# Transposing the first normalised input inside the edge-counting stage of a four-layer graph network

## The chip, the cores and the metric

The kernel is one program on one core of a Trainium2 chip. The metric is the time of one execution on the device in microseconds (us), and lower is better. Engines are named as in the profile: PE is TensorE's matmul side (PEld its weight loads), DVE is VectorE, ACT is ScalarE, POOL is GpSimd, SP is SyncE, which here only issues transfers. L769 is line 769 of the kernel before. Semaphores are counters that an engine raises when an instruction is done and that another waits on.

## The reference

Four graph layers run one after the other on 512 nodes with 512 features and 8704 edges. Each takes `h = relu(layernorm(x))`, applies a layer and adds the result to x. The first is an attention layer over a dense mask made from the edge list:

```python
h = jnp.maximum(_layernorm(x, axis=-1), 0.0)
q = (x @ Wq + bq).reshape(N, H, HEAD)        # x is h here; k and v in the same way
scores = jnp.einsum('nhd,mhd->nhm', q, k) / np.sqrt(HEAD)
adj = jnp.zeros((N, N)).at[edge_index[0], edge_index[1]].set(1.0)
scores = jnp.where(adj[:, None, :] == 0, -1000000000.0, scores)
attn = jax.nn.softmax(scores, axis=1)
```

What matters here is the beginning: from the edge list the matrix of edge counts (512 by 512) and the sums of edge attributes, from x the first h, and from h the twelve 128-row tiles of q, k and v. Everything else (attention, the feed-forward part and the layers 2 to 4) follows behind and is the same before and after.

## The kernel before

**Counting stage.** The 8704 edges are 68 tiles of 128, in 17 quads of four tiles. For each tile DVE writes two one-hot matrices and the low part of the edge attributes (`oh_src` L1214, `oh_cnt` L1216, `e_split` L1219), ACT the high part of the attributes (`high_parts`, L514), and PE makes four matmuls: two count products into a pair of PSUM banks (L764), the sums of attributes into bank 4 (L767), and the transposed attributes into bank 5 or 7 (L769), which ACT copies out two tiles at a time (`take_pair`, L519). The last of the four raises `counted`. The one-hot buffers and `e_split` are four tiles deep, so DVE and ACT can be that much ahead of PE, and PE waits with each pair of tiles until the bank it writes is taken (`ea_evac`). The counts are summed in three groups of quads (0 to 4, 5 to 10, 11 to 16). At the end of a group PE closes its banks (L749) and ACT copies them out (`take_group`, L532), for the second group after quad 12.

**Beside it.** DVE makes the layer-norm statistics of x in quads 1 to 4, ACT writes h (`relu_norm`, L486, four instructions) ahead of quad 11, POOL writes the high parts of the weights of q, k and v (`high_qkv`, L361: of q and k in the counting stage, of v after the last tile), and DVE the low parts (`low_qkv`, L1225: those of q behind each of the quads 11 to 14).

**Between counting and projections.** Every product of the projections is made of three: high by high, high by low and low by high. So PE needs the transposed h as a high part (`hT_hi`) and a low part (`hT0_lo`). After the last tile PE transposes the four row tiles of h (16 small matmuls, L729) in turn into banks 6 and 7, ACT writes the rounded copy (`take_hT`, L492), DVE subtracts that from the bank (`low_hT`, L1252), and only then may the next but one transpose write the bank. `hT0_lo` lies over the one-hot buffers, so it can't be written before the last tile is counted. PE starts its first projection when all four low parts are there (`hT_low`).

**Projections.** `project_in(n)` makes tile n of the twelve (n = 0 to 3 for q, 4 to 7 for k, 8 to 11 for v) with 12 products of 128x512 (L741, L742, L743) into bank 6 or 7 in turn, and DVE takes each out (`take(n)`, L1265 for q, L1267 for k). Between the takes DVE works off a fixed list: the low parts of the weights of k, the digits of the counts (L1272 to L1297, into `CT`), the low parts of the weights of v, the mask and the degrees. The attention scores start behind take(7).

Of the kernel before, what the change touches and what calls it, by code (L numbers as in the profile page):

```python
# [6 lines left out]
def gnn_stack_kernel(nc, ins, out):  # L7
# [20 lines left out]
    P = 128  # L28
# [19 lines left out]
    with ctx:  # L48
# [423 lines left out]
        def _(eng):  # L472
# [56 lines left out]
            def take_group(g, to):  # L529
                eng.wait_ge(s["counts"], g + 1)  # L530
                for t in range(2):
                    eng.activation(to[:, t, :], bank[2 * (g % 2) + t][:, :], ACT.Copy).then_inc(s["ct_taken"], 1)  # L532

            def quads(a, b):
                with eng.Fori(a, b) as i:
                    high_parts(i, 0)
                    take_pair(i - 1, 1)
                    high_parts(i, 1)
                    take_pair(i, 0)

            for (a, b), loaded in zip(EA_PARTS[1:], (s["ea_in1"], s["ea_in2"], s["ea_in3"])):
                eng.wait_ge(loaded, 16)
                if a == 1:
                    quads(a, b)
                else:
                    quads(a, a + 2)
                    take_group((a == 11) * 1, sums_ab[:, 2 * (a == 11):2 * (a == 11) + 2, :])
                    quads(a + 2, b)
                for t in range(NT):
                    if a == 1:  # L550
                        inverse_deviation(LN_IN0, t)
                    if a == 5:
                        relu_norm(LN_IN0, t, 0, s["h_ready"])
            take_pair(QUADS - 1, 1)

            for t in range(NT):
                take_hT(0, t, bank[6:8], hT_hi)

# [166 lines left out]
        def _(eng):  # L725
# [48 lines left out]
            for g, (a, b) in enumerate(GROUPS):  # L774
                if g:
                    need(eng, s["ct_taken"], 2 * (g - 1))
                    for t in range(2):
                        clear(bank[2 * (g % 2) + t][:, :])
                with eng.Fori(max(a, 1), b) as i:
                    for q in range(4):  # L780
                        if q % 2 == 0:
                            eng.wait_ge(s["ea_evac"], 2 * i - 1 + q // 2)
                        count(4 * i + q, q, g)
                for t in range(2):
                    mm = close(bank[2 * (g % 2) + t][:, :])
                if g == len(GROUPS) - 1:
                    mm = close(bank[4][:, :])
                mm.then_inc(s["counts"], 1)
# [7 lines left out]

            eng.wait_ge(s["idx_taken"], 4)
            eng.wait_ge(s["ea_evac"], 2 * QUADS)
            for t in range(NT):
                if t >= 2:  # L800
                    eng.wait_ge(s["hT_low"], t - 1)
                transpose_h(0, t, bank[6:8])


            def project_in(n):
# [5 lines left out]
                at = slice(t * P, (t + 1) * P)  # L811
                for c in range(NT):
                    w, x = (qkv_hi[j][:, c, :], qkv_lo[j][:, c, :]), (hT_hi[:, c, :], hT0_lo[:, c, :])
# [3 lines left out]

            eng.wait_ge(s["hT_low"], NT)
            for n in range(NT + 2):
# [349 lines left out]
        def _(eng):  # L1169
# [77 lines left out]

            def low_hT(t):

                at = slice(t * P, (t + 1) * P)  # L1250
                eng.wait_ge(s["hT_taken"], t + 1)
                eng.tensor_tensor(hT0_lo[:, :, at], bank[6 + t % 2].rearrange("p (c n) -> p c n", n=P),  # L1252
                                  hT_hi[:, :, at].bitcast(f32), ALU.subtract).then_inc(s["hT_low"], 1)

            for t in range(NT):
                low_hT(t)

# [365 lines left out]
```

## Times and profile before

| | |
|---|---|
| time, median of 3 runs | 805.03 us (804.56 to 807.37) |
| the profiled execution's own time | 808.34 us |
| its span in the profile | 806.6 us |
| PE busy in the span | 752.0 us (93%) |
| DVE busy | 611.0 us (76%) |
| ACT busy | 425.8 us (53%) |
| mean granted clock of PE, of full speed | 0.966 |

The span goes from the first to the last instruction that the profile records. A number of microseconds that is found in the trace is taken off the median as it is. A row of the timeline has its start, its duration, engine, line, operation, what it writes and reads, and, in square brackets, how long the engine had been idle and what ended that. An instruction's duration holds its start-up and its tail, which overlap with its neighbours: the distance of two starts is what one costs in a row of many.

### The profile page before, as it was taken

The numbers are of one execution on the slowest core, as the hardware profiler recorded it, in microseconds if no ns is written. First come the engines' busy times: TensorE is split into PE (matmuls) and PEld (weight loads), VectorE is DVE, ScalarE is ACT, GpSimd is POOL, SyncE is SP. The second block draws the span as 40 slices with busy tenths as digits, with TensorE's granted clock in tenths as the row PEclk, the third lists the DMA queues.
The fourth block names the chain that finished last, engine by engine and source line by source line (L and its number), as shares of the span: only waits on it lengthen the run. The fifth ranks groups of instructions, "written<-read, shape, count | busy, mean of one in ns | idle before, by whom it ended". The sixth has DMA issues, their size and how long they took to land.

```text
span 806.6 us, 13093 instructions
## 1 busy us (share of the span) xinstructions
PE 752.0 (93%) x3677; PEld 561.7 (70%) x3678; DVE 611.0 (76%) x1117; ACT 425.8 (53%) x841; POOL 285.3 (35%) x296
## 2 busy tenths in 40 slices
PE   6898888899899997999999999999999999779996
PEld 4666776563357445888888888888888744647774
DVE  7988778997546517899999999999999726545567
ACT  3443112341442206887888888878888524542340
POOL 2411301001230067666666666656650002262120
PEclk9999999999999998999999999999999999569999
DMA  9621405004100368876755555555560200000001
GB/s 239 212 93 65 139 1 193 16 1 144 27 0 1 130 163 209 193 179 165 174 117 123 117 123 123 122 113 121 123 120 7 79 1 20 1 1 1 0 0 52
DMA packets 41770, 74.83 MB, mean 93 GB/s; under 512 B 12771, under 2 KB 17275, under 8 KB 41358
## 3 DMA queue, kind: packets, MB, share of 16 engines
q0 software_dynamic: 18448, 46.33, 25.3%
q1 hardware_dynamic: 23294, 28.13, 11.1%
q8 instruction: 16, 0.26, 0.1%
q14 instruction: 12, 0.10, 0.0%
HBM read 66.85 MB, written 7.60 MB: 92 GB/s over the span
## 4 chain that ended last, share of the span: by engine, by line
PE 76%; DVE 14%; issue 3%; ACT 3%; POOL 1%; DMA 1%; DVEq 0%; ACTq 0%; SPq 0%; POOLq 0%
PE banks L735 9%; PE banks L1011 8%; PE banks L999 8%; PE banks L1000 8%; PE banks L998 8%; PE banks L741 4%; PE banks L742 4%; PE banks L743 4%; PE banks L976 4%; PE banks L764 2%; PE banks L1017 2%; PE banks L993 2%; PE banks L981 2%; PE banks L982 2%; DVE smx L1325 2%
## 5 line engine op out<-in xcount | busy, mean ns | idle before, releaser
L414 POOL DMA_INDIRECT WA<-dst_table,idx_now x68 | 114.0, 1676 | 20.7 <-issue 20.7
L999 PE MATMUL banks<-w_lo,h_hi 128*128 128x512 f32 x272 | 108.2, 398 | 0.0
L1000 PE MATMUL banks<-w_hi,h_lo 128*128 128x512 f32 x272 | 108.0, 397 | 0.0
L998 PE MATMUL banks<-w_hi,h_hi 128*128 128x512 f32 x272 | 107.7, 396 | 0.0
L405 POOL DMA_INDIRECT WA<-src_table,idx_now x68 | 72.8, 1070 | 36.7 <-POOL idx_now L401 26.3
L1011 PEld LDWEIGHTS banks<-oh,mB 128*128 128x128 f32 x600 | 77.4, 192 | 7.5 <-issue 1.5
L1011 PE MATMUL banks<-oh,mB 128*128 x600 | 74.2, 269 | 0.9 <-issue 0.9
L1462 DVE SCALAR_TENSOR_TENSOR mB<-uB,banks 128x512 f32<-128x512 f32 x68 | 46.8, 688 | 23.5 <-ACT uB L636 22.7
L634 ACT ACTIVATE uB<-uB 128x512 f32<-128x512 f32 x68 | 43.0, 633 | 33.2 <-DVE uB L1484 32.8
L1000 PEld LDWEIGHTS banks<-w_hi,h_lo 128*128 128x128 f32 x272 | 51.7, 190 | 12.0
L999 PEld LDWEIGHTS banks<-w_lo,h_hi 128*128 128x128 f32 x272 | 51.5, 189 | 11.8
L764 PE MATMUL banks<-oh_cnt,oh_src 128*128 128x512 f32 x136 | 49.9, 449 | 8.9 <-DVE oh_cnt L1216 8.7
L998 PEld LDWEIGHTS banks<-w_hi,h_hi 128*128 128x128 f32 x272 | 51.6, 190 | 9.3
L631 ACT ACTIVATE eA<-banks 128x512 f32<-128x512 f32 x66 | 39.5, 599 | 26.0 <-PE banks L982 25.1
L400 POOL COPY idx_now<-src_i 128x2 int32 (+1 forms) x34 | 13.9, 410 | 107.5 <-PE banks L982 52.7
L1484 DVE SCALAR_TENSOR_TENSOR uB<-eB 128x512 f32<-128x512 f32 x68 | 47.4, 698 | 2.3
L1458 DVE SCALAR_TENSOR_TENSOR uA<-eA 128x512 f32<-128x512 f32 x66 | 45.8, 693 | 3.6
L1477 DVE SCALAR_TENSOR_TENSOR mA<-uA,banks 128x512 f32<-128x512 f32 x66 | 45.3, 686 | 2.4 <-ACT uA L647 2.1
L976 PE MATMUL banks<-ident,WA 128*128 128x128 f32 x272 | 41.8, 277 | 5.3 <-DMA WA<-dst_table,idx_now 3.9
L1471 DVE TENSOR_TENSOR h_lo<-mA,h_hi 128x512 fp32r<-128x512 f32 x66 | 45.2, 685 | 0.0
L479 ACT ACTIVATE lnv<-bn_mv,eps_c 128x1 f32<-128x1 f32 x40 | 11.7, 292 | 62.6 <-DVE bn_mv L1188 62.6
L636 ACT ACTIVATE uB<-uB 128x512 f32<-128x512 f32 x68 | 43.0, 633 | 2.2
(274 smaller groups left out, 1802.0 us busy)
## 6 DMA issues: line engine op xcount, KB each, us to landing
WA<-in_L_gnn_W SPq DMA_DIRECT2D x6, 1024.0 KB, 6.9
eaT<-eaT_dram SPq DMA_DIRECT2D x34, 128.0 KB, 2.3
WA<-in_L_gnn_W POOLq DMA_DIRECT2D x4, 1024.0 KB, 10.5
eaT_dram<-eaT_out SPq DMA_DIRECT2D x3, 1280.0 KB, 4.5
WA<-in_L_gnn_Ws SPq DMA_DIRECT2D x3, 1024.0 KB, 5.6
WA<-in_edge_attr SPq DMA_DIRECT2D x2, 768.0 KB, 10.3
WA<-src_table,idx_now POOLq DMA_INDIRECT x68, 3.5
WA<-dst_table,idx_now POOLq DMA_INDIRECT x68, 4.8
```

The costliest lines, as they stand in the source:

```text
L405: eng.indirect_dma_start(out=G[:, 2 * k + j, :], out_offset=None, in_=src_table, in_offset=bass.IndirectOffsetOnAxis(ap=idx_now[:, k, j:j ...
L414: eng.indirect_dma_start(out=G[:, 2 * k + j, :], out_offset=None, in_=dst_table, in_offset=bass.IndirectOffsetOnAxis(ap=idx_now[:, k, 2 + ...
L735: mm = eng.matmul(to, a, b, start=(j == 0), stop=(j == len(lhs) - 1))
L764: eng.matmul(bank[2 * (g % 2) + t][:, :], oh_src[:, q, t * P:(t + 1) * P], oh_cnt[:, q, :], start=first, stop=False, skip_group_check=True)
L976: eng.matmul(bank[p][:, (2 * c + j) * P:(2 * c + j + 1) * P], G[:, 2 * g + j, f], ident[:, :], is_transpose=True, start=(c == 0 and j == 0 ...
L998: eng.matmul(to, hi, w2_hi[:, c, :], start=False, stop=False)
L999: eng.matmul(to, hi, w2_lo[:, c, :], start=False, stop=False)
L1000: mm = eng.matmul(to, lo, w2_hi[:, c, :], start=False, stop=(c == NT - 1))
L1011: eng.matmul(bank[4 + t][:, ws(w)], mB[:, q, t * P:(t + 1) * P], oh[:, q, ws(w)], start=False, stop=False, skip_group_check=True)
L1458: eng.scalar_tensor_tensor(uA[:, p, :], eA[:, p, :], 2.0, eA[:, p, :], ALU.add, ALU.mult).then_inc(s["sqA"], 1)
L1462: eng.scalar_tensor_tensor(mB[:, q, :], uB[:, p, :], 1.0, bank[2 + p][:, :], ALU.subtract, ALU.mult, reverse0=True).then_inc(s["mishB"], 1)
L1484: eng.scalar_tensor_tensor(uB[:, 1 - p, :], eB[:, 1 - p, :], 2.0, eB[:, 1 - p, :], ALU.add, ALU.mult).then_inc(s["sqB"], 1)
```

## The change

The transposes of h move into the counting stage, four in front of each of the quads 12 to 15, always into bank 6, which the counting does not use. ACT copies each result twice: as it is into `CT` (not in use before the digits of the counts) and rounded into `hT_hi`. ACT's and PE's loops over the quads are partly written out for that. The low parts are made after the last tile as before, but from `CT` in SBUF and by chunks of features instead of row tiles. The first projection issues its eight products with the high part of h first and the four with the low part behind, each of which waits only for its own chunk.

```diff
@@ ACT
+            def quad(i, t=None):
+                high_parts(i, 0)
+                take_pair(i - 1, 1)
+                high_parts(i, 1)
+                if t is not None:
+                    eng.wait_ge(s["hT_ready"], t + 1)
+                    turned = bank[6].rearrange("p (c n) -> p c n", n=P)
+                    eng.activation(CT[:, :, t * P:(t + 1) * P], turned, ACT.Copy)
+                    eng.activation(hT_hi[:, :, t * P:(t + 1) * P], turned, ACT.Copy).then_inc(s["hT_taken"], 1)
+                take_pair(i, 0)
...
-                    quads(a, a + 2)
-                    take_group((a == 11) * 1, sums_ab[:, 2 * (a == 11):2 * (a == 11) + 2, :])
-                    quads(a + 2, b)
+                    quads(a, a + 1)
+                    if a == 5:
+                        quads(a + 1, a + 2)
+                        take_group(0, sums_ab[:, 0:2, :])
+                    else:
+                        quad(a + 1, 0)
+                        take_group(1, sums_ab[:, 2:4, :])
+                        for t in range(1, NT):
+                            quad(a + 1 + t, t)
+                    quads(a + 2 if a == 5 else a + 1 + NT, b)
...
-            for t in range(NT):
-                take_hT(0, t, bank[6:8], hT_hi)
@@ PE
+                if g == len(GROUPS) - 1:
+                    count_quad(a)
+                    eng.wait_ge(s["idx_taken"], 4)
+                    for t in range(NT):
+                        eng.wait_ge(s["h_ready"], t + 1)
+                        need(eng, s["hT_taken"], t)
+                        transposes(h, t, bank[6]).then_inc(s["hT_ready"], 1)
+                        count_quad(a + 1 + t)
+                    a += 1 + NT
+                with eng.Fori(max(a, 1), b) as i:
+                    count_quad(i)
...
-            eng.wait_ge(s["idx_taken"], 4)
             eng.wait_ge(s["ea_evac"], 2 * QUADS)
-            for t in range(NT):
-                if t >= 2:
-                    eng.wait_ge(s["hT_low"], t - 1)
-                transpose_h(0, t, bank[6:8])
+            eng.wait_ge(s["hT_taken"], NT)
...
-                for c in range(NT):
+                if n == 0:
+                    for c in range(NT):
+                        for w in (qkv_hi[j], qkv_lo[j]):
+                            eng.matmul(bank[6], w[:, c, at], hT_hi[:, c, :], start=(c == 0 and w is qkv_hi[j]), stop=False)
+                    for c in range(NT):
+                        eng.wait_ge(s["hT_low"], c + 1)
+                        mm = eng.matmul(bank[6], qkv_hi[j][:, c, at], hT0_lo[:, c, :], start=False, stop=(c == NT - 1))
+                for c in range(NT) if n else ():
...
-            eng.wait_ge(s["hT_low"], NT)
             for n in range(NT + 2):
                 project_in(n)
@@ DVE
-            def low_hT(t):
-
-                at = slice(t * P, (t + 1) * P)
-                eng.wait_ge(s["hT_taken"], t + 1)
-                eng.tensor_tensor(hT0_lo[:, :, at], bank[6 + t % 2].rearrange("p (c n) -> p c n", n=P),
-                                  hT_hi[:, :, at].bitcast(f32), ALU.subtract).then_inc(s["hT_low"], 1)
-
-            for t in range(NT):
-                low_hT(t)
+            eng.wait_ge(s["hT_taken"], NT)
+            eng.wait_ge(s["counted"], T)
+            for c in range(NT):
+                eng.tensor_tensor(hT0_lo[:, c, :], CT[:, c, :], hT_hi[:, c, :].bitcast(f32), ALU.subtract
+                                  ).then_inc(s["hT_low"], 1)
```

Names in the rows of the order below: `banks` are the PSUM banks, `hT_lo` is `hT0_lo`, `WA_r` holds the split weights, `zrow` is the row of zeros with which banks are closed. First PE from the last tile of the counting into the first projection, before:

```order
L764 MATMUL banks<-oh_cnt,oh_src 128x512 x2
L767 MATMUL banks<-oh_cnt,e_split 128x512
L769 MATMUL banks<-ident_r,e_split 128x128
L779 REGISTER_ALU
L779 COMPARE_AND_BRANCH
L749 MATMUL banks<-zrow 128x512 x3
L729 MATMUL banks<-ident,h 128x128 x16
L741 MATMUL banks<-hT_hi,WA_r 128x512
L742 MATMUL banks<-hT_lo,WA_r 128x512
L743 MATMUL banks<-hT_hi,WA_r 128x512
```

The same place on PE after the change:

```order
L776 MATMUL banks<-oh_cnt,oh_src 128x512 x2
L779 MATMUL banks<-oh_cnt,e_split 128x512
L781 MATMUL banks<-ident_r,e_split 128x128
L806 REGISTER_ALU
L806 COMPARE_AND_BRANCH
L761 MATMUL banks<-zrow 128x512 x3
L835 MATMUL banks<-hT_hi,WA_r 128x512 x8
L838 MATMUL banks<-hT_lo,WA_r 128x512 x4
```

The 16 transposes are gone from between the closing and the first projection, and that projection now reads `hT_lo` only in its last four products. PE again, in front of quad 13, after the change:

```order
L781 MATMUL banks<-ident_r,e_split 128x128
L741 MATMUL banks<-ident,h 128x128 x4
L776 MATMUL banks<-oh_cnt,oh_src 128x512 x2
L779 MATMUL banks<-oh_cnt,e_split 128x512
L781 MATMUL banks<-ident_r,e_split 128x128
```

Four of them stand between two tiles there, and so in front of quads 12, 14 and 15. Last ACT, in quad 12 and at the beginning of quad 13, after the change (before, the same instructions stood there without the two of lines 541 and 542):

```order
L514 ACTIVATE e_split<-WA 128x64 x2
L519 ACTIVATE eaT_out<-banks 128x256
L514 ACTIVATE e_split<-WA 128x64 x2
L541 ACTIVATE CT<-banks 128x4x128
L542 ACTIVATE hT_hi<-banks 128x4x128
L519 ACTIVATE eaT_out<-banks 128x256
L532 ACTIVATE sums_ab<-banks 128x512 x2
L514 ACTIVATE e_split<-WA 128x64 x2
```

What moved on ACT: four copies from behind the last tile, and four new ones, stand in pairs ahead of the first `take_pair` of quads 12 to 15.

## Rows read from the trace of the kernel before

**Rows 1.** Busy time by stretch: us, busy (instructions) by engine, PE clock, DMA.

```profile
53.50:79.40 25.90, 22.73 (x97) 17.25 (x96) 23.55 (x74) 10.81 (x40) 3.71 (x4) 0.93 0.13 53
79.40:84.90 5.50, 3.11 (x22) 1.91 (x20) 2.64 (x5) 3.45 (x7) 5.07 (x10) 1.00 0.49 177
...
98.90:111.30 12.40, 10.25 (x55) 8.10 (x53) 12.18 (x18) 0.41 (x2) 0.00 (x0) 1.00 0.00 0
```

**Rows 2.** Timeline of all engines from the last counted tile to the first projection.

```profile
79.25 0.23 PE L769 MATMUL banks<-ident_r,e_split 128*128 128x128 f32 x1
...
79.41 0.82 PE L749 MATMUL banks<-zrow 1*128 1x512 bf16 x3
...
79.54 2.29 POOL L361 CAST WA_r<-WA 128x512 fp32r<-128x512 f32 x4 [15.51 <-PE banks L769]
...
80.15 1.09 PE L729 MATMUL banks<-ident,h 128*128 128x128 f32 x8
80.85 1.08 ACT L492 ACTIVATE hT_hi<-banks 128x512 fp32r<-128x512 f32 x2 [0.95 <-PE banks L729]
81.48 1.29 DVE L1252 TENSOR_TENSOR hT_lo<-banks,hT_hi 128x512 fp32r<-128x512 f32 x2 [3.02 <-ACT hT_hi L492]
...
83.55 1.29 DVE L1252 TENSOR_TENSOR hT_lo<-banks,hT_hi 128x512 fp32r<-128x512 f32 x2 [0.78 <-ACT hT_hi L492]
...
84.89 0.50 PE L741 MATMUL banks<-hT_hi,WA_r 128*128 128x512 f32 x1 [1.41 <-DVE hT_lo L1252]
...
85.23 0.40 PE L742 MATMUL banks<-hT_lo,WA_r 128*128 128x512 f32 x1
```

**Rows 3.** Timeline of PE: the first product of the second projection.

```profile
87.76 0.39 PE L741 MATMUL banks<-hT_hi,WA_r 128*128 128x512 f32 x1
```

**Rows 4.** Timeline of DVE behind the low parts: takes of projections 0, 1, 2 and 4.

```profile
84.76 2.49 DVE L1225 TENSOR_TENSOR WA_r<-WA,WA_r 128x512 fp32r<-128x512 f32 x4
88.04 0.75 DVE L1265 TENSOR_SCALAR qT<-banks,bcol 128x512 f32<-128x512 f32 x1 [0.80 <-PE banks L743]
...
90.71 0.75 DVE L1265 TENSOR_SCALAR qT<-banks,bcol 128x512 f32<-128x512 f32 x1 [0.78 <-PE banks L743]
...
93.46 0.75 DVE L1265 TENSOR_SCALAR qT<-banks,bcol 128x512 f32<-128x512 f32 x1 [0.86 <-PE banks L743]
...
98.95 0.75 DVE L1267 TENSOR_SCALAR kT<-banks,bcol 128x512 f32<-128x512 f32 x1 [0.36 <-PE banks L743]
```

**Rows 5.** Timeline of PE at the border of quads 13 and 14.

```profile
67.79 0.22 PE L769 MATMUL banks<-ident_r,e_split 128*128 128x128 f32 x1
68.47 0.69 PE L764 MATMUL banks<-oh_cnt,oh_src 128*128 128x512 f32 x2 [0.46 <-DVE oh_cnt L1216]
...
69.33 0.70 PE L764 MATMUL banks<-oh_cnt,oh_src 128*128 128x512 f32 x2
```

**Rows 6.** Timeline of ACT: the splits for quad 13, and take_pair(15, 0).

```profile
63.11 0.41 ACT L514 ACTIVATE e_split<-WA 128x64 fp32r x2
...
74.47 0.38 ACT L519 ACTIVATE eaT_out<-banks 128x256 f32 x1 [1.64 <-PE banks L769]
```

**Rows 7.** Timeline of DVE: the second one-hot of tile 52, quad 13's first.

```profile
63.46 0.85 DVE L1216 TENSOR_SCALAR oh_cnt<-iota_n,dst_f 128x512 fp32r<-128x512 f32 x1
```

**Rows 8.** Line L1225: its 12 instructions, ns min/median/max, first and last start.

```profile
L1225 DVE TENSOR_TENSOR WA_r<-WA,WA_r x12: 678/683/685, 57.6 to 103.7; 128x512 fp32r<-128x512 f32 x12
```

**Rows 9.** Timeline of POOL and DVE around one cast in the counting stage.

```profile
57.61 0.68 DVE L1225 TENSOR_TENSOR WA_r<-WA,WA_r 128x512 fp32r<-128x512 f32 x1
...
57.86 0.91 POOL L361 CAST WA_r<-WA 128x512 fp32r<-128x512 f32 x1 [13.67 <-PE banks L769]
```

**Rows 10.** Timeline of DVE: the stall ahead of quad 11.

```profile
54.91 0.23 DVE L1219 TENSOR_TENSOR e_split<-WA,e_split 128x64 fp32r<-128x64 f32 x1 [2.21 <-ACT e_split L514]
```

**Rows 11.** Busy time by stretch behind that stall, columns as in rows 1.

```profile
55.00:59.00 4.00, 3.56 (x10) 2.75 (x11) 4.00 (x13) 1.42 (x7) 0.91 (x1) 0.60 0.00 0
```

**Rows 12.** Transfers issued between 79 and 85: KB each, us to landing.

```profile
eaT_dram<-eaT_out SPq DMA_DIRECT2D x1, 512.0 KB, 2.6
```

More of the change, by code:

```diff
@@ L532, in take_group @@
                     eng.activation(to[:, t, :], bank[2 * (g % 2) + t][:, :], ACT.Copy).then_inc(s["ct_taken"], 1)
+            def quad(i, t=None):
[8 more added lines that the diff above has]
+                take_pair(i, 0)
             def quads(a, b):
                 with eng.Fori(a, b) as i:
[L536 to L539, printed above, removed]
+                    quad(i)
             for (a, b), loaded in zip(EA_PARTS[1:], (s["ea_in1"], s["ea_in2"], s["ea_in3"])):
@@ L778, in _, with count_quad @@
                         clear(bank[2 * (g % 2) + t][:, :])
-                with eng.Fori(max(a, 1), b) as i:
+                def count_quad(i):
                     for q in range(4):
```

## The prediction, made before the changed kernel ran

> **What bounds the kernel now.** I read the busy time by stretch first, to see which engine sets the pace in each, then the timeline where one stretch goes over into the next. In the last part of the counting DVE sets it: it is busy 23.55 of 25.90 us and PE 22.73 [rows 1], and in front of each of the quads 13 to 15 PE stands idle for DVE, 0.46 us in front of quad 14 [rows 5]. Then come 5.5 us, 79.40 to 84.90, in which no engine that counts is full: DVE is busy 2.64 us and PE 3.11 [rows 1]. There the row tiles of h go one after another through PE, ACT and DVE: DVE waits 3.02 us for the first rounded copy, PE stands for DVE with the next transposes and 1.41 us more ahead of the first projection, which starts at 84.89 [rows 2]. From there PE runs without a gap, and DVE waits 0.80, 0.78, 0.86 and 0.36 us for it ahead of takes 0, 1, 2 and 4 [rows 4], so PE is the bound up to 98.95. From take(4) on DVE is: busy 12.18 of 12.40 us [rows 1], up to the first scores at 111.3. Both stretches hang on the moment at which projection 0 starts. What the reader is to see is that the 5.5 us are a chain of latencies between two full stretches, so what is cut out of them comes off the end.
>
> **What the change takes out.** Before, the second projection starts at 87.76 [rows 3]. After it, by my count: the closing of the banks starts at 79.41 as before, and the next PE instruction at 80.15 [rows 2], now the first product. Twelve products follow. The first costs 0.34 us (84.89 to 85.23 [rows 2]), each other (87.76 - 85.23) / 11 = 0.23 us [rows 2, 3]. The eight with the high part end at 80.15 + 0.34 + 7 x 0.23 = 82.10 and the four with the low part at 82.10 + 4 x 0.23 = 83.02, if none has to wait. 87.76 - 83.02 = **4.74 us**.
>
> **Do the low parts come in time?** DVE may start them when the last tile is counted. POOL waits for the same count and starts at 79.54 [rows 2], so I take 79.55. Four subtractions of this shape with both inputs in SBUF take 2.49 us in a row [rows 4], some 0.60 us apart, so they are ready at 80.2, 80.8, 81.4 and 82.0 and wanted at 82.10, 82.33, 82.56 and 82.79. The last has 0.75 us to spare. Nothing is added to the sum. Without that cover the last low part's delay counts fully.
>
> **Does DVE keep up behind them?** Its next work, the low weights of k, takes 2.49 us and then ends at 84.5, so take(0) starts at 84.5 instead of at 88.04 - 4.74 = 83.3. From take(0) to the start of the wait ahead of take(1) it has 90.71 - 0.78 - 88.04 = 1.89 us of work [rows 4], and reaches take(1) at 86.4, where PE is ready at 90.71 - 4.74 = 86.0: 0.4 late. Another 93.46 - 0.86 - 90.71 = 1.89 us and it reaches take(2) at 88.3, where PE is ready at 88.7. The lag is gone, banks 6 and 7 were free in time for projections 2 and 3 (at 83.0 + 12 x 0.23 = 85.8 and at 88.5), and at take(4) all is 4.74 us earlier. take(0) also overwrites the memory of the transposed attributes, whose last transfer lands 2.6 us after its issue [rows 12]. It is issued when ACT has taken the last pair, near 79.9, so it lands at 82.5, 2.0 us before it is wanted.
>
> **What the counting stage takes on.** *PE:* 16 transposes. Eight take 1.09 us [rows 2], so four take about 0.5, in front of each of the quads 12 to 15. In front of quad 14 PE has a gap from 68.01 (67.79 + 0.22) to 68.47 [rows 5], where DVE is busy with the low weights of q. It fits to 0.04 us, and the tiles behind come at DVE's pace of 0.86 us (68.47 to 69.33 [rows 5]), not at PE's. So I take nothing for it. If no gap hid them, they would cost 4 x 0.5 = 2.0 us. *ACT:* two copies instead of one for each row tile. Two of this shape take 1.08 us [rows 2], and the wait for the next pair that they fall into is 1.64 us long in front of take_pair(15, 0) [rows 6]. The narrowest place is quad 12, where `take_group` and the splits for quad 13 follow. The splits start at 63.11 [rows 6] and move by PE's 0.5 us to 63.6. The first of the two is done at 63.8, and DVE wants it behind the one-hot that ends at 63.46 + 0.85 = 64.3 [rows 7]. Half a microsecond is left, so nothing for this either. *DVE* has no instruction more. *POOL and SP* keep their order. The later start of nothing that they issue is on the path: the high weights of v are not wanted before DVE's low ones, some 20 us later.
>
> **The sum.** 0 for the counting stage, -4.74 us for the 5.5 us, 0 behind it, because each later load is issued on an event of the work and moves with it. On the profiled execution 806.6 - 4.7 = 801.9 us of span, on its own time 808.34 - 4.7 = 803.6. That execution was 3.3 us slower than the median of the runs. Taken off the median: 805.03 - 4.74 = **800.3 us**.
>
> **A contended port.** The four casts of POOL start at 79.54 and take 2.29 us [rows 2], that is 0.57 each, exactly while DVE now makes the low parts. Before, DVE read a PSUM bank in this place. The rows that come nearest are the twelve subtractions of weights, which last 678 to 685 ns whatever runs beside them [rows 8]. In one of them a cast began 0.25 us behind it and took 0.91 us, where those after the last tile take 0.57: the cast paid [rows 9]. I follow these and charge DVE nothing, and POOL's delay is covered as above. The Trainium skill (SBUF — State Buffer, "Who interferes with whom") speaks against that: a DVE instruction with two inputs in SBUF contends with a GpSimd instruction that reads SBUF, and the one that starts first keeps the port to its end. By that rule the two could take turns, which is the first rival. The trace shows only the order in which DVE was first.
>
> **Rivals.**
> 1. *Low parts and casts take turns.* If each low part waits for one cast, the last is ready at 79.55 + 4 x (0.57 + 0.60) = 84.2, the second projection starts at 84.5 and take(0) follows the low weights of k at 86.7. Two stretches of 1.89 us later DVE reaches take(2) at 90.5, against 93.46: 3.0 us gained, **802.0 us**. For it: both wait for one and the same count. Against it: [rows 8, 9], and that a single wait for the first cast (0.57) is still covered by the 0.75. Chance 0.12.
> 2. *The counting stage stretches.* The transposes or their hand-over to ACT don't fit the gaps, up to 2.0 us: 805.03 - 4.74 + 2.0 = **802.3 us**. For it: the fit to 0.04 us. Against it: PE catches up afterwards. Chance 0.13.
> 3. *ACT starves DVE; slower.* Ahead of quad 11 four long instructions of ACT in a row already held up the splits: DVE stood 2.21 us [rows 10], and PE's clock was at 0.60 of full speed over the next 4 us, so four fifths of that time at 1.2 GHz and the rest at 2.4 [rows 11]. If the two copies did that at each of the four quads, DVE alone would lose 4 x 2.2 = 8.8 us: 805.03 - 4.74 + 8.8 = **809.1 us**. It turns the sign when the loss at each quad is over 4.74 / 4 = 1.2 us. Against it: the half microsecond at quad 12, more elsewhere. Chance 0.05.
> 4. *The change doesn't do what it says.* The order on PE and ACT shows the moved instructions where they should be. What remains is a wait behind the stage that I don't see, or other drops of PE's clock. Chance 0.08, of either sign, within some 2 us of the forecast.
>
> **How the numbers follow.** The forecast has 0.62, rival 1 0.12, rival 2 0.13, rival 3 0.05, rival 4 0.08. The forecast's own range is 799.5 to 801.5: its upper bound of gain is the whole stretch of 5.5 us. The runs of before spread by 2.8 us, and their medians may well move by 0.5. At the upper end rivals 1 and 2 can come together: 1.7 us lost by the one and 1.5 of the 2.0 by the other give 803.5. So 799.0 to 803.5 for 8 in 10. A measurement of this kernel can tell about 0.5% from no change, which is 4.0 us or 801.0. The forecast lies 0.7 us beyond that, so I count 0.8 of its chance as faster, and of rivals 1, 2 and 4 about a quarter: 0.50 + 0.08 = 0.58. Slower is rival 3 with little else, 0.04. Within 0.5% is the rest, 0.38.
>
> **What would show it.** In the profile after: the first product of the projections at 80.2 and the second projection at 83.0; DVE's first low part at 79.55 and the four 0.6 us apart (rival 1: about 1.2 apart); the last tile's L769 (there L781) at 79.25 as before (rival 2: up to 2 us later); no idle time of DVE over 0.3 us in quads 12 to 15 (rival 3); take(2) at 88.7 and take(4) at 94.2; the first scores at 106.5 instead of 111.3; and PE's clock at full speed from 60 on. It would be wrong altogether if the scores came 4.7 us earlier and the end of the kernel did not.

## The result and the profile after

| | before | after |
|---|---|---|
| median | 805.01 us (804.56 to 807.37) | 800.35 us (799.47 to 800.53) |
| ratio with its 95% interval | | 0.993 [0.9911, 0.995] |
| profiled execution: own time, span | 808.34, 806.6 us | 800.35, 798.4 us |
| last counted tile, last matmul (L769, now L781) | 79.25 | 79.33 |
| first product of the projections | 84.89 | 80.23 |
| second projection | 87.76 | 84.21 |
| first attention scores | 111.3 | 108.0 |

The median of before is now of four runs, one more than above. The forecast was 800.3 us. The time was met, but not by the working: the scores come 3.3 us earlier, not 4.8, and the ends of the two traces lie 8.2 us apart. So there are three numbers to bring together, 3.3, 4.7 (the medians) and 8.2. The timeline of the changed kernel from the last counted tile on, all engines (columns as in [rows 2]):

```profile
79.33 0.22 PE L781 MATMUL banks<-ident_r,e_split 128*128 128x128 f32 x1
...
79.48 0.82 PE L761 MATMUL banks<-zrow 1*128 1x512 bf16 x3
...
79.62 3.66 POOL L361 CAST WA_r<-WA 128x512 fp32r<-128x512 f32 x4 [15.17 <-PE banks L781]
79.66 4.16 DVE L1277 TENSOR_TENSOR hT_lo<-CT,hT_hi 128x512 fp32r<-128x512 f32 x4 [1.12 <-PE banks L781]
...
80.23 2.14 PE L835 MATMUL banks<-hT_hi,WA_r 128*128 128x512 f32 x8
...
82.20 1.15 PE L838 MATMUL banks<-hT_lo,WA_r 128*128 128x512 f32 x3
...
83.88 0.50 PE L838 MATMUL banks<-hT_lo,WA_r 128*128 128x512 f32 x1 [0.52 <-DVE hT_lo L1277]
...
84.21 0.39 PE L753 MATMUL banks<-hT_hi,WA_r 128*128 128x512 f32 x1
```

The eight high products start at 80.23 and end at 82.2, as forecast. But the four low parts last 4.16 us instead of 2.49 [rows 4], and beside them POOL's four casts 3.66 instead of 2.29 [rows 2]. The last low product waits for its low part and starts at 83.88 where 82.79 was forecast, so the second projection starts at 84.21 instead of 83.02. Narrow windows of the timeline of POOL and DVE take the two groups apart:

```profile
79.62 0.61 POOL L361 CAST WA_r<-WA 128x512 fp32r<-128x512 f32 x1 [15.17 <-PE banks L781]
79.66 1.11 DVE L1277 TENSOR_TENSOR hT_lo<-CT,hT_hi 128x512 fp32r<-128x512 f32 x1 [1.12 <-PE banks L781]
80.18 1.07 POOL L361 CAST WA_r<-WA 128x512 fp32r<-128x512 f32 x1
80.70 1.09 DVE L1277 TENSOR_TENSOR hT_lo<-CT,hT_hi 128x512 fp32r<-128x512 f32 x1
81.20 1.07 POOL L361 CAST WA_r<-WA 128x512 fp32r<-128x512 f32 x1
```

The first cast, 0.04 us ahead of the first low part, lasts 0.61 us. From then on an instruction of the one engine starts some 0.5 us behind one of the other, in turn, and each lasts about 1.1 us, against some 0.6 where they don't meet. DVE behind that:

```profile
83.75 2.48 DVE L1251 TENSOR_TENSOR WA_r<-WA,WA_r 128x512 fp32r<-128x512 f32 x4
86.16 0.73 DVE L1287 TENSOR_SCALAR qT<-banks,bcol 128x512 f32<-128x512 f32 x1
...
87.95 0.74 DVE L1287 TENSOR_SCALAR qT<-banks,bcol 128x512 f32<-128x512 f32 x1
...
90.08 0.75 DVE L1287 TENSOR_SCALAR qT<-banks,bcol 128x512 f32<-128x512 f32 x1 [0.27 <-PE banks L755]
...
95.63 0.75 DVE L1289 TENSOR_SCALAR kT<-banks,bcol 128x512 f32<-128x512 f32 x1 [0.41 <-PE banks L755]
```

These answer to [rows 4]. Takes 0 and 1 are late (no wait in their brackets), at take(2) DVE has caught up and waits for PE again, which is the step that was forecast, 1.4 us behind its forecast time. At take(4), 95.63 against 98.95, 3.3 us are left, and as much at the scores. Busy time by stretch (columns as in [rows 1]):

```profile
53.50:79.40 25.90, 24.48 (x113) 18.87 (x112) 23.67 (x74) 14.01 (x48) 3.63 (x4) 0.93 0.13 53
80.20:98.90 18.70, 17.81 (x75) 13.49 (x75) 17.95 (x22) 1.77 (x4) 10.46 (x15) 1.00 0.46 150
```

In the counting stage PE has taken on 1.75 us and ACT 3.2 (24.48 and 14.01 against 22.73 and 10.81 in [rows 1]) and the stage ends where it did. The timeline of PE at the border of quads 13 and 14 shows where the transposes went:

```profile
67.87 0.23 PE L781 MATMUL banks<-ident_r,e_split 128*128 128x128 f32 x1
67.93 0.61 PE L741 MATMUL banks<-ident,h 128*128 128x128 f32 x4
68.56 0.70 PE L776 MATMUL banks<-oh_cnt,oh_src 128*128 128x512 f32 x2
```

They stand in the gap that [rows 5] show open, and the next tile starts at 68.56 instead of 68.47. On ACT's timeline the splits for quad 13 start at 63.42 (63.11 in [rows 6], 63.6 forecast) and the wait of take_pair(15, 0) has shrunk from 1.64 to 0.66:

```profile
63.42 0.41 ACT L514 ACTIVATE e_split<-WA 128x64 fp32r<-128x64 f32 x2
...
74.46 0.38 ACT L519 ACTIVATE eaT_out<-banks 128x256 f32<-128x256 f32 x1 [0.66 <-PE banks L781]
```

### The profile page after: what moved, and what is told of

It reads as the page before. It is cut to its first block, busy times and chain, and to the rows that moved or that the text cites. A ratio compares the mean times of both kernels' runs of the same rounds, so it can differ in the third digit from the quotient of the medians.

```text
span 798.4 us, 12972 instructions
## 1 busy us (share of the span) xinstructions
PE 747.0 (94%) x3677; PEld 559.0 (70%) x3678; DVE 612.3 (77%) x1117; ACT 426.1 (53%) x845; POOL 294.5 (37%) x296
## 4 chain that ended last, share of the span: by engine, by line
PE 77%; DVE 14%; ACT 4%; issue 3%; DMA 1%; POOL 0%; DVEq 0%; ACTq 0%; SPq 0%; POOLq 0%
PE banks L747 9%; PE banks L1037 8%; PE banks L1026 8%; PE banks L1025 8%; PE banks L1024 8%; PE banks L753 4%; PE banks L755 4%; PE banks L754 4%; PE banks L1002 4%; PE banks L776 3%; PE banks L1043 2%; PE banks L1007 2%; PE banks L1019 2%; PE banks L1008 2%; DVE smx L1347 2%
## 5 line engine op out<-in xcount | busy, mean ns | idle before, releaser
L405 POOL DMA_INDIRECT WA<-src_table,idx_now x68 | 76.5, 1124 | 36.7 <-POOL idx_now L401 26.3
```

What stands on the lines that cost most here:

```text
L405: eng.indirect_dma_start(out=G[:, 2 * k + j, :], out_offset=None, in_=src_table, in_offset=bass.IndirectOffsetOnAxis(ap=idx_now[:, k, j:j ...
```

## The experiments

Each is given by its edit of the changed kernel, unless it says otherwise. "Behind the last tile" is the distance from the start of the last counted tile's last matmul. It takes out that this tile itself starts anywhere from 78.4 to 79.9 in the traces, without a link to the edits.

| kernel | second projection, behind the last tile | first scores, behind the last tile | median, us | ratio [95%] |
|---|---|---|---|---|
| before, first trace | 8.5 | 32.0 | 805.01 | 1 |
| before_again | 8.5 | 32.0 | 804.77 | 1.0009 [0.9981, 1.0037] |
| after | 4.9 | 28.6 | 800.35 | 0.993 [0.9911, 0.995] |
| after_again | 4.9 | 28.6 | 800.91 | 0.9957 [0.9936, 0.9978] |
| after_third | 4.9 | 28.6 | 800.26 | 0.9936 [0.9921, 0.995] |
| casts_behind_low | 3.8 | 28.4 | 801.01 | 0.996 [0.9941, 0.9978] |
| v_high_on_act | 3.8 | 27.4 | 800.69 | 0.9944 [0.9925, 0.9962] |
| v_high_on_act_again | 3.8 | 27.4 | 800.06 | 0.994 [0.9917, 0.9963] |
| transposes_twice | 4.9 | 28.6 | 803.14 | 0.9967 [0.995, 0.9983] |
| act_longer | 4.9 | 28.6 | 801.58 | 0.9967 [0.9949, 0.9985] |
| pe_delay_16 | 8.6 | 32.2 | 804.28 | 0.9985 [0.9965, 1.0005] |
| old_product_order | 9.0 | 32.6 | 806.25 | 1.002 [0.9993, 1.0047] |
| v_act_old_order | 7.4 | 31.0 | 803.32 | 0.9967 [0.9953, 0.9981] |
| high_first_alone | 9.4 | 33.0 | 804.19 | 0.9993 [0.9976, 1.001] |

### Two traces 8.2 us apart

**before_again** is the kernel before, unchanged.

> The kernel before, unchanged, for a second trace of it. The first trace shows projection 1 starting 3.55 us earlier after the change (87.76 against 84.21), the scores 3.3 us earlier, but the whole span 8.2 us shorter, with PE's mean clock at 0.973 against 0.966. Theory A: the trace of before caught more time at 1.2 GHz late in the kernel than its usual run does; then this trace is near 803.3 us long, its landmarks up to the scores (111.3) are those of the first trace within 0.2 us, and most of the 4.9 us beyond the scores are gone. Theory B: the change itself shortens the later stages; then this span is again near 806 us.

Its scores start at 111.3, as in the first trace, and its span is 801.6 us instead of 806.6. The 5 us lie behind the scores. Busy time by stretch of the first trace of before, and of before_again:

```profile
680.00:740.00 60.00, 49.99 (x200) 33.78 (x199) 29.78 (x65) 24.82 (x55) 21.46 (x17) 0.72 0.00 1
```

```profile
680.00:740.00 60.00, 48.91 (x213) 33.73 (x212) 32.33 (x70) 27.33 (x61) 21.92 (x17) 0.80 0.00 1
```

The first trace of before ran this stretch at a lower granted clock and has fewer instructions in it (200 matmuls against 213). So 5 of the 8.2 us have nothing to do with the change.

**after_again** is the changed kernel, unchanged, run beside before_again on the same chip.

> The changed kernel, unchanged, for a second trace and more runs. Both theories expect about 800.3 us, 4.7 us under the kernel before. Theory A: the second span is within 1 us of the first (798.4), and beyond the scores (108.0) it differs from the second trace of before by 1.3 us or so. Theory B: by 4 us or more.

Low parts 4.16 us again, scores at 107.7: 3.6 us ahead of before_again's, 3.4 when both are counted from the last tile. Its span is 797.8, 3.8 below before_again's. Single executions are a weak measure of the end, though: a third trace of the changed kernel (after_third, below) spans 801.4 us, as long as before_again's. What is steady is the landmark: in all five traces of the two kernels the scores stand 32.0 us behind the last tile before the change and 28.6 after it, 3.4 less. For the end only the medians serve.

### Why the low parts took 4.16 us

**casts_behind_low** lets POOL's four casts wait for the low parts.

```diff
-            eng.wait_ge(s["counted"], T)
+            eng.wait_ge(s["hT_low"], NT)
             high_qkv(2)
```

> POOL's four casts of the high weights of v wait for DVE's four low parts instead of for the last count, so the two don't meet. Theory 1 (low parts and casts share a port and take turns, which stretches the low parts from 2.49 to 4.16 us): the low parts take 2.5 us again, ready by 82.1, the last product of projection 0 does not wait, the second projection starts at 83.1 instead of 84.2, the scores 1.3 us earlier than in the changed kernel; end about 799.1 us. Rival (the low parts are slow for what they read and write, CT and hT_hi, not for POOL): they stay at 4.1 us and nothing moves. The casts end 2.5 us later than in the kernel before, which neither theory charges.

Timeline of DVE, then of POOL:

```profile
78.75 2.50 DVE L1277 TENSOR_TENSOR hT_lo<-CT,hT_hi 128x512 fp32r<-128x512 f32 x4 [1.11 <-PE banks L781]
81.16 3.73 DVE L1251 TENSOR_TENSOR WA_r<-WA,WA_r 128x512 fp32r<-128x512 f32 x4
...
85.48 1.89 DVE L1294 TENSOR_SCALAR CT<-sums_ab 128x2048 int32<-128x2048 int32 x1
```

```profile
81.31 4.06 POOL L361 CAST WA_r<-WA 128x512 fp32r<-128x512 f32 x4 [17.76 <-DVE hT_lo L1277]
```

Alone, the low parts take 2.50 us and the second projection starts 3.8 us behind the last tile, which is the forecast's 83.02 - 79.25. So the casts were the cause. Moved, they meet the next subtractions with two inputs in SBUF, which last 3.73 us instead of 2.48, and of the 1.1 us won at the second projection 0.2 are left at the scores. The expectation had charged nothing for that meeting. It had asked for 1.3 us at the scores and for 799.1 us at the end, where the median is 801.01. Of the two places tried for these casts behind the last tile neither is free.

**v_high_on_act** takes the casts away from POOL: ACT makes them behind `take_group(2)`.

```diff
@@ POOL
-            high_qkv(2)
@@ ACT
             take_group(2, sums_c)
+            eng.wait_ge(s["wv_in"], 16)
+            eng.wait_ge(s["hi_done"], 2 * NT)
+            for c in range(NT):
+                eng.activation(qkv_hi[2][:, c, :], slot(2)[:, c, :], ACT.Copy).then_inc(s["hi_done"], 1)
```

> The changed kernel, with the four casts of the high weights of v made by ACT behind its copies of the counts (ACT has nothing else to do there until the scores); POOL only keeps its transfers, which start 3.5 us earlier. Theory 1 (what costs is that POOL and DVE meet at a port, first at the low parts, and with the casts put behind them at the low weights and digits): low parts 2.5 us, low weights of k 2.5 us, neither product nor take waits for the lag; second projection 3.65 us behind the last tile's L781 instead of 4.9, scores at 27.3 us behind it instead of 28.7, so 4.6 us earlier than in the kernel before; end 799.6 us, 1.3 under the changed kernel. Rival (DVE's own list sets the time and had absorbed the turns): scores within 0.4 us of the changed kernel's, end at 800.6 to 801.

```profile
79.34 2.50 DVE L1280 TENSOR_TENSOR hT_lo<-CT,hT_hi 128x512 fp32r<-128x512 f32 x4 [1.12 <-PE banks L784]
81.76 2.49 DVE L1254 TENSOR_TENSOR WA_r<-WA,WA_r 128x512 fp32r<-128x512 f32 x4
84.17 0.74 DVE L1290 TENSOR_SCALAR qT<-banks,bcol 128x512 f32<-128x512 f32 x1
...
88.55 0.75 DVE L1290 TENSOR_SCALAR qT<-banks,bcol 128x512 f32<-128x512 f32 x1 [0.71 <-PE banks L758]
```

That is DVE's timeline, and ACT's shows the casts beside it, harming none of them:

```profile
80.99 2.19 ACT L574 ACTIVATE WA_r<-WA 128x512 fp32r<-128x512 f32 x4
```

In this other kernel, without casts on POOL, the forecast's own course came about: low parts 2.50, take(2) at 88.55 (88.7 forecast), scores 27.4 us behind the last tile, 4.6 earlier than in the kernel before.

**v_high_on_act_again** and **after_third** are the version with ACT's casts and the changed kernel once more, beside each other on one chip, to see whether that reaches the end.

> The changed kernel with the casts of v's high weights on ACT once more, beside the changed kernel on the same chip, since its first end time (800.7 us of few runs) showed only 0.2 of the 1.3 us by which the scores came earlier. Theory 1 (what is gained ahead of the scores reaches the end, and the first figure was scatter of the late stages): about 1.3 us under the changed kernel of this call. Rival (the late stages take it back): the same as the changed kernel within 0.3 us.

> The changed kernel, as the companion of the other three: 4.1 to 4.7 us under the kernel before, scores at 107.9 +- 0.3.

Behind the last tile the scores come 1.2 us earlier with ACT's casts, as in the first pair. The medians, 800.06 and 800.26, differ by 0.2, which is the rival's number, but the intervals overlap almost wholly and the wider of them is 3.7 us wide (0.9917 to 0.9963), so they don't exclude the 1.3 us of theory 1 either. The version is ahead of the changed kernel at the scores in both its traces and isn't told apart from it at the end. No version of the study beats the changed kernel by a measurable amount.

### Does the counting stage pay?

**transposes_twice** makes every transpose twice, **act_longer** puts one long copy more into ACT's quad 14, into memory that is written again later.

```diff
                         need(eng, s["hT_taken"], t)
+                        transposes(h, t, bank[6])
                         transposes(h, t, bank[6]).then_inc(s["hT_ready"], 1)
```

```diff
                     eng.activation(CT[:, :, t * P:(t + 1) * P], turned, ACT.Copy)
+                    if t == 2:
+                        eng.activation(hT0_lo[:, 1:4, :], bank[6].unsqueeze(1).to_broadcast([P, 3, N]), ACT.Copy)
```

> The changed kernel with every transpose in the counting stage made twice, 16 small matmuls more, 0.37 us for four of them. Theory 1 (DVE sets the pace of quads 12 to 15 and PE has about 0.5 us left in each): the last tile is late by at most 0.4 us, end +0.4 us or nothing. Rival (the gaps are full with the first four): 4 x 0.37 = 1.5 us later, end +1.5 us.

> The changed kernel with one more copy on ACT between the two of quad 14, three times as wide as they are, into memory that is written again before it is read: about 1.4 us in a place where ACT's wait was 0.66 us long. Theory 1 (the splits run far enough ahead of DVE, which wants the first of quad 15 about 1.5 us after it is there): nothing moves, end +0 us. Rival (ACT's wait is all that there is): DVE stands for the splits by 0.75 us, the last tile 0.75 us late, and PE may drop to 1.2 GHz behind a stall; end +0.8 us or more.

Busy time by stretch of transposes_twice, and ACT's timeline of act_longer:

```profile
60.00:79.00 19.00, 19.00 (x110) 16.32 (x109) 18.37 (x58) 11.75 (x38) 2.01 (x3) 1.00 0.17 70
```

```profile
69.35 1.46 ACT L543 ACTIVATE hT_lo<-banks 128x1536 fp32r<-128x1536 f32 x1
70.69 0.61 ACT L544 ACTIVATE hT_hi<-banks 128x512 fp32r<-128x512 f32 x1
71.16 0.41 ACT L519 ACTIVATE eaT_out<-banks 128x256 f32<-128x256 f32 x1
```

PE has no gap left over 19 us, and ACT's take_pair finds its bank long full. The last tiles start at 79.34 and 79.49, against 79.33, but with a scatter of 1.5 us in this time that says little. A common event ahead of the stage takes the scatter out: the first matmul behind DVE's stall ahead of quad 11 [rows 10]. It is, in the timelines of PE of before, after, transposes_twice and act_longer:

```profile
55.19 0.50 PE L767 MATMUL banks<-oh_cnt,e_split 128*128 128x512 f32 x1 [0.87 <-DVE e_split L1219]
55.15 0.50 PE L779 MATMUL banks<-oh_cnt,e_split 128*128 128x512 f32 x1 [0.86 <-DVE e_split L1245]
54.98 0.50 PE L779 MATMUL banks<-oh_cnt,e_split 128*128 128x512 f32 x1 [0.86 <-DVE e_split L1246]
55.41 0.50 PE L781 MATMUL banks<-oh_cnt,e_split 128*128 128x512 f32 x1 [0.87 <-DVE e_split L1247]
```

From there to the last tile's last matmul it is 24.06 us before the change (24.14 in before_again) and 24.18 after it (24.04 and 24.08 in after_again and after_third), so the moved transposes cost 0.1 us at the most. With every transpose made twice it is 24.36, some 0.25 more (theory 1 had at most 0.4), and with the longer copy 24.08. The stage had more room than the 0.04 us fit at quad 14 let one think. At the end act_longer's median is 801.58, about 1 us over the changed kernel's, and that of transposes_twice is 803.14, 2 to 3 us over it, although the landmarks of both agree with the changed kernel's to 0.1 us from the last tile to the scores. Their intervals still touch those of the changed kernel in the table. In the trace of transposes_twice the stretch from 680 to 740 has the clock at 0.74, against 0.80 in the first trace of the changed kernel, but v_high_on_act's has 0.74 too, with a median of 800.69. I take these 2 to 3 us for scatter of the late stages; that isn't shown, and another cause isn't excluded.

### Does a shift reach the end?

**pe_delay_16** puts 16 products more behind projection 0, written to a bank that nobody reads.

```diff
-            for n in range(NT + 2):
+            project_in(0)
+            for k in range(16):
+                eng.matmul(bank[5], qkv_hi[0][:, k % NT, 0:P], hT_hi[:, k % NT, :], start=True, stop=True)
+            for n in range(1, NT + 2):
```

> The changed kernel with 16 products of 128x512 more on PE between projections 0 and 1, into a bank that nobody reads: 16 x 0.23 = 3.7 us of delay at full clock. Theory 1 (PE is the bound up to take(4), DVE has 0.3 to 0.4 us of lag to give, and nothing behind absorbs a shift): scores 3.3 to 3.7 us later than in the changed kernel, at 111.4; end +3.5 us, within the scatter at the kernel before's 805. Rival (DVE or a later stage has slack of its own): under 2 us at the scores, or under 2 us at the end.

PE spends 16 x 0.23 = 3.7 us on them. The scores come 3.6 us later than in the changed kernel, and the medians of the two, run beside each other, are 4.0 apart (804.28, 800.26). With its scores at 32.2 us, where the kernel before has them (32.0), this kernel is also back at that kernel's time (0.9985 [0.9965, 1.0005]). So a shift of 3.6 us at the scores reaches the end. For one of 1.2 us that wasn't seen (v_high_on_act_again, 0.2 by the medians), and the scatter is too wide to tell.

### Each half of the change alone

**old_product_order** has the transposes in the counting stage, but projection 0 in its old order behind all four low parts.

```diff
-                if n == 0:
-                    for c in range(NT):
-                        for w in (qkv_hi[j], qkv_lo[j]):
...
-                for c in range(NT) if n else ():
+                for c in range(NT):
...
+            eng.wait_ge(s["hT_low"], NT)
             for n in range(NT + 2):
```

> The changed kernel without its second part: projection 0 waits for all four low parts and issues its products in the old order. The low parts are ready at 83.8 there, because of the turns with the casts, and all twelve products follow: second projection at 83.9 + 0.34 + 11 x 0.23 = 86.7 instead of 84.2. Theory 1: 2.5 us are lost at the projections, PE being the bound behind them, and the end is at about 802.8 us. Rival (DVE, busy until 86.2 with the low weights of k, hides it): under 1 us lost, end at 801.0 or less.

Timeline of PE:

```profile
84.20 0.77 PE L753 MATMUL banks<-hT_hi,WA_r 128*128 128x512 f32 x1 [3.77 <-DVE hT_lo L1271]
84.77 0.63 PE L754 MATMUL banks<-hT_lo,WA_r 128*128 128x512 f32 x1
85.19 0.63 PE L755 MATMUL banks<-hT_hi,WA_r 128*128 128x512 f32 x1
...
87.33 0.42 PE L754 MATMUL banks<-hT_lo,WA_r 128*128 128x512 f32 x1
87.59 0.39 PE L755 MATMUL banks<-hT_hi,WA_r 128*128 128x512 f32 x1
```

The first product starts 4.7 us behind the last tile, against 84.89 - 79.25 = 5.6 in the kernel before [rows 2], and yet the scores come 0.5 us later than there. Behind 3.77 us of idle time PE's products stand 0.43 us apart instead of 0.23, until 87.3. Busy time by stretch has the clock at 0.58 there, which is 3.2 of the 3.8 us at 1.2 GHz:

```profile
84.20:88.00 3.80, 3.80 (x10) 3.04 (x11) 2.16 (x4) 0.00 (x0) 3.50 (x8) 0.58 0.74 254
```

Theory 1 had asked for 2.5 us between this kernel and the changed one, the rival for under 1. At the scores it is (112.03 - 79.47) - (107.96 - 79.33) = 3.9, and the clock is the rest: seven products slower by 0.43 - 0.23 make 1.4. The median, 806.25, is some 3.5 us over the 802.8 of theory 1.

**high_first_alone** is the kernel before with only the new order of products, into bank 5 since banks 6 and 7 still hold transposes.

```diff
-                for c in range(NT):
+                if n == 0:
+                    eng.wait_ge(s["hT_taken"], NT)
...
+                    eng.wait_ge(s["hT_low"], NT)
...
+                for c in range(NT) if n else ():
...
-                t, got = n % NT, bank[6 + n % 2]
+                t, got = n % NT, bank[6 + n % 2] if n else bank[5]
```

> The kernel before with only the new order of projection 0: the transposes stay behind the counting, the eight products with the high part (into bank 5, as 6 and 7 are still being read) start when ACT has the fourth rounded copy, near 84.1, the four with the low part follow. Theory 1: the eight overlap only the last low part, so projection 0 starts 0.7 us earlier than in the kernel before and the end is at 804.3 us. Rival (the order alone is what gains): 3 us or more. A loss is possible if the products of the high part run at half clock; they follow 0.9 us gaps as before, so neither theory expects it.

```profile
82.91 1.25 PE L729 MATMUL banks<-ident,h 128*128 128x128 f32 x8 [0.98 <-DVE hT_lo L1259]
84.94 3.64 PE L816 MATMUL banks<-hT_hi,WA_r 128*128 128x512 f32 x8 [0.78 <-ACT hT_hi L492]
88.42 1.09 PE L819 MATMUL banks<-hT_lo,WA_r 128*128 128x512 f32 x4
```

Neither theory, but the loss that the last sentence names. PE's wait ahead of the first product is 0.78 us instead of 1.41, as intended, and then eight products take 88.42 - 84.94 = 3.48 us, 0.43 each. Busy time by stretch has PE at 1.2 GHz for nearly all of it:

```profile
84.90:88.40 3.50, 3.46 (x8) 2.79 (x9) 3.02 (x6) 1.55 (x4) 3.29 (x6) 0.51 0.94 349
```

The second projection starts 9.4 us behind the last tile instead of 8.5: some 0.6 us are won ahead of the first product, and 8 x 0.20 = 1.6 lost to the clock. The scores come 1.0 us later than in the kernel before instead of 0.7 earlier. The median, 804.19, is theory 1's 804.3 all the same, and its interval, 0.9976 to 1.001, ends just short of a loss of 1.0 us (1.0012). So most runs of this kernel may not have had the fall that the traced one, of 807.77 us, had.

**v_act_old_order** is v_high_on_act without the new order of products, and leaves PE a shorter wait than old_product_order does.

> The kernel with v's casts on ACT, but without the new order of projection 0: it waits for all four low parts. With the port free these are ready 2.8 us behind the last tile's L769 (L784 there). Theory 1 (the order is worth what the eight products cover, about 1.9 us, and PE's clock stays up as its gap is only 1.9 us and not 3.8 as with the casts on POOL): second projection 5.8 us behind that tile, scores 2.0 us later than with the order, at 108.5; end 2 us above that kernel. Rival (PE's clock falls behind any gap of this kind): the first products at 0.43 us each, another 1 to 2.5 us.

```profile
82.47 0.77 PE L756 MATMUL banks<-hT_hi,WA_r 128*128 128x512 f32 x1 [2.11 <-DVE hT_lo L1274]
83.04 0.63 PE L757 MATMUL banks<-hT_lo,WA_r 128*128 128x512 f32 x1
83.46 0.63 PE L758 MATMUL banks<-hT_hi,WA_r 128*128 128x512 f32 x1
```

The clock fell behind 2.11 us of waiting as well. The scores come 31.0 us behind the last tile, 3.6 later than with the new order. 2.0 were expected if the clock held, and seven slow products are 1.4 more. The medians are 3.3 apart (803.32, 800.06).

These three kernels have one trace each, and the clock doesn't always follow the code. In all fourteen traces PE waits 0.86 or 0.87 us at the stall ahead of quad 11. Behind that the clock fell in ten and stayed up in four: after_third, act_longer, v_act_old_order and high_first_alone. Busy time by stretch of the changed kernel, after_again and then after_third:

```profile
55.00:60.00 5.00, 4.68 (x15) 3.70 (x16) 5.00 (x17) 1.13 (x6) 1.07 (x1) 0.66 0.00 0
55.00:60.00 5.00, 3.70 (x18) 2.74 (x18) 4.58 (x13) 2.52 (x13) 2.26 (x2) 1.00 0.00 0
```

It is the same program, once with a fall and once without. So one trace doesn't show that an edit brings the clock down. At projection 0 it stayed up in all nine traces with both halves of the change and fell in both with waits of 2.11 and 3.77 us, which makes the wait the likely cause. In high_first_alone the waits were shorter than in the two traces of the kernel before, where the clock stayed up, so there the fall may be chance, as the median suggests too.

## Why the prediction was right, and where it was not

**What bounds the kernel.** Right. The 5.5 us were a chain of latencies between two full stretches; it was cut, and pe_delay_16 shows that the projections behind it pass a shift of this size on to the end.

**What the change takes out.** Right as a count. With the contention gone (casts_behind_low, v_high_on_act) the second projection starts 3.8 us behind the last tile, and 83.02 - 79.25 is 3.77.

**Do the low parts come in time?** Wrong: the last is ready at 83.8, not 82.0, and 1.2 us of it came through to the second projection.

**A contended port.** This is the step that failed. It charged DVE nothing, because twelve subtractions of weights last 678 to 685 ns whatever runs beside them [rows 8] and a cast beside one of them paid [rows 9]. Those rows show only the order in which DVE was already running. Where both engines are let off by the same count with four instructions each, they take turns: 4.16 us for four low parts, 1.04 each, and 3.66 for four casts. That is rival 1, which had 0.12. Its sizes were near: 1.17 us for each pair and 3.0 us gained, against 1.04 and 3.4. Its time, 802.0 us, was not: the mechanism was the rival's and the time the forecast's. The Trainium skill (SBUF — State Buffer, "Who interferes with whom") had said that a DVE instruction with two inputs in SBUF contends with a GpSimd instruction that reads SBUF. By that rule the low parts should slow down here and ACT's casts should leave them alone, and both came about, 4.16 and 2.50 us. Rule and rows did not disagree before either: the rows held one of its two cases.

**Does DVE keep up?** Right in kind, at take(2), with all times 1.4 to 1.7 us later than forecast, the low parts' delay. The bank and the transfer of the attributes held nobody up.

**The counting stage.** Right: 24.0 to 24.2 us from the stall to the last tile with the moved transposes, 24.1 without, and room that transposes_twice and act_longer hardly used up. Rivals 2 and 3 did not happen. The splits of quad 13 came at 63.42.

**The sum.** 4.74 us was forecast ahead of the scores, and 3.4 came. With the right price for the low parts, 4.74 - 1.2 = 3.5, the same working gives 805.03 - 3.5 = 801.5 us. Three comparisons of the medians gave 4.7, 4.1 and 5.3 (805.01 - 800.35, 804.99 - 800.91, 805.6 - 800.26), and their intervals share 0.9936 to 0.995, 4.0 to 5.2 us. So the forecast of 800.3 met the measured 800.35 with a term 1.2 us too large: an agreement to 0.05 us that is luck. Some 0.6 to 1.8 us of the measured gain aren't located. act_longer, with the changed kernel's landmarks, gains 3.3 us (804.86 - 801.58), no more than the 3.4 that are located. Part of the rest may be the scatter of the late stages: from the first scores to the end of the span the traces of this study take 690.1 to 695.3 us, in no relation to the edits (690.3 and 695.3 for the kernel before alone). Whether there is more to it stays open.

**The clock.** The prediction had "PE's clock at full speed from 60 on", and up to the scores it was (1.00 from 80.2 to 98.9). It had not asked on what that hangs. In the two traces in which the eight high products don't fill the wait the clock falls: there the new order of products is worth 3.9 and 3.6 us at the scores, 2.5 and 2.0 by the expectations for the products that it brings forward, and 1.4 for the clock. Neither half of the change by itself gives a gain that these runs tell from nothing (1.002 and 0.9993), and both together give 0.993 to 0.996. The half with the transposes is held back by the turns with POOL as well: without them, in v_act_old_order, its scores come 1.0 us earlier than in the kernel before (0.9967 [0.9953, 0.9981]).

## What to carry to other kernels

Work issued into a wait of PE gets itself done, and it may also keep the clock up for what follows, which here was 1.4 of 3.9 us in one pair of traces and of 3.6 in another. So two edits that show no gain alone can give one together, and both must be tried together. Whether the clock falls behind a short wait can differ between two executions of one program, so look at several traces before an edit is blamed for it. When an instruction of DVE changes from PSUM to two inputs in SBUF, look at what POOL is let off by the same event, and don't take the price from rows in which DVE was already running. Where the late stages scatter by as much as the gain, compare landmarks behind a common event and use the medians only for the end.

## What the runs showed of the hardware

DVE subtractions of 128x512 with both inputs in SBUF and POOL casts of 128x512, released together, took turns instruction by instruction: four and four in 4.16 and 3.66 us, against 2.50 and 2.29 apart. With DVE starting first it was 3.73 and 4.06. ACT making the same casts (2.19 us) cost DVE nothing.

DVE's 2048-element int32 instruction took 1.89 us beside POOL in casts_behind_low, where it takes 1.22 otherwise, and POOL's four transfer issues of L375 took 3.79 us in the changed kernel instead of 1.99.

PE's granted clock fell to 1.2 GHz for some seven or eight products behind 3.77 us of waiting, behind 2.11, and behind two gaps of 0.98 and 0.78 us with eight small transposes between them. It did not fall in the two traces of the kernel before, where PE at this place had gaps of 0.98 and 1.41 us around the same transposes. Behind a wait of 0.87 us in the counting stage it fell in ten of fourteen traces, and not in the other four, one of them a trace of the changed kernel, whose other two traces show the fall. What tells these cases apart isn't settled here.
